# A two-layer graph network on one core: message parts made before the scatter, table clearing split over two queues

## What was changed

A row of the message table becomes 49 f32 words instead of 33: three bf16 parts of 32 features, and the place as two bf16. The parts are made in the message stage: VectorE multiplies into PSUM, ScalarE copies out part one, VectorE subtracts, ScalarE copies out part two, VectorE subtracts again. The last stage feeds TensorE straight from the loaded rows and has four load buffers instead of two; ScalarE has no work left in it. In the first block SyncE still clears the edge table, while ScalarE's queue clears the message table and the table of g, ahead of the sign passes; the wait for these stores stands at the end of the ranking block.

```diff
-    m2_all = nc.dram_tensor("messages_by_bucket", [T2 * P + GI * P * J3, D + 1], F32).ap()
+    m2_all = nc.dram_tensor("messages_by_bucket", [T2 * P + GI * P * J3, MW], F32).ap()      # MW = 49
...
+            def clear(eng, tables, signal):
+                n = 0
+                for table in tables:
+                    flat = table.rearrange("(p a) w -> p (a w)", p=P)
+                    for at in range(0, flat.shape[1], 3200):
+                        m = min(3200, flat.shape[1] - at)
+                        eng.dma_start(flat[:, at:at + m], zeros[:, 0:m]).then_inc(signal, 16)
+                        n += 1
+                return n
...
                 # first block, SyncE
-                    for table in (r3, m2, gx):
-                        (the same loop, on s_fill)
+                    n = clear(sp, (r3,), s_fill)
...
                 # first block, ScalarE
                     act.wait_ge(s_split, 2)
+                    act.wait_ge(s_zero, 1)
+                    cleared.append(clear(act, (m2, gx), s_fill2))
                     for h in range(1, HB):
                         ...
                         act.activation(signs[h % 4][:], hi_d[:, 0:IT1], ACT.Sign, bias=above[:, h:h + 1], scale=1.0,
                                        accum_out=nsign[:, h:h + 1]).then_inc(s_sign, 1)
...
                     make_row(IT1 - 1, (IT1 - 1) % 2, (IT1 - 1) // 2)        # ranking block, ScalarE
+                    act.wait_ge(s_fill2, 16 * cleared[0])
...
                 # message stage, VectorE
-                            dve.tensor_copy(ms[j][:, :, D], rec[j][:, :, W_LO_D]).then_inc(s_mm, 1)
+                            dve.tensor_copy(part_of[j][:, :, 3 * D:3 * D + 2], rec[j][:, :, W_LO_D].unsqueeze(2).broadcast_to([P, J3, 2])).then_inc(s_mm, 1)
...
-                            dve.tensor_tensor(ms[j][:, :, 0:D], ge[j][:], pw[:, j, :].unsqueeze(2).broadcast_to([P, J3, D]),
+                            dve.tensor_tensor(pmsg[j % 2][:], ge[j][:], pw[:, j, :].unsqueeze(2).broadcast_to([P, J3, D]),
                                               ALU.mult).then_inc(s_mm, 1)
...
+                            dve.wait_ge(s_q1, n + 1)
+                            dve.tensor_tensor(prest[j % 2][:], pmsg[j % 2][:], part_of[j][:, :, 0:D], ALU.subtract).then_inc(s_mm, 1)
+                            dve.wait_ge(s_q2, n + 1)
+                            dve.wait_ge(s_mm, n * MP + (MP * GI + 7))
+                            dve.tensor_tensor(part_of[j][:, :, 2 * D:3 * D], prest[j % 2][:], part_of[j][:, :, D:2 * D],
+                                              ALU.subtract).then_inc(s_mm, 1)
...
                 # message stage, ScalarE
+                            act.copy(part_of[j][:, :, 0:D], pmsg[j % 2][:]).then_inc(s_q1, 1)
...
+                            act.copy(part_of[j][:, :, D:2 * D], prest[j % 2][:]).then_inc(s_q2, 1)
...
                 # last stage
-                mr = [sb(f"mr{b}", [P, J2, D + 1]) for b in range(2)]
+                mr = [sb(f"mr{b}", [P, J2, MW]) for b in range(4)]
+                rows_b = [m[:].bitcast(BF16) for m in mr]
...
                         dve.wait_ge(s_ldn[b], i * 16 + 16)
-                        dve.wait_ge(s_p1, it + 1)
-                        dve.tensor_tensor(rest[b][:], mr[b][:, :, 0:D], parts[b][:, 0], ALU.subtract).then_inc(s_r1, 1)
-                        dve.wait_ge(s_sum, it + 1)
+                        dve.wait_ge(s_sum, it + 3)
...                      (the one-hots, from rows_b instead of key_n)
-                        dve.wait_ge(s_p2, it + 1)
-                        dve.tensor_tensor(parts[b][:, 2], rest[b][:], parts[b][:, 1], ALU.subtract).then_inc(s_p3, 1)
...
-                (all of ScalarE's program in this stage)
...
                         pe.wait_ge(s_on, it + 1)
-                        pe.wait_ge(s_p3, it + 1)
                         hold(pe)
                         for u in range(J2):
                             for k in range(3):
-                                last = pe.matmul(acc[:, bass.ds(regs[u // RUN] * D, D)], on[b][:, u, :], parts[b][:, k, u, :],
+                                last = pe.matmul(acc[:, bass.ds(regs[u // RUN] * D, D)], on[b % 2][:, u, :], rows_b[b][:, u, k * D:(k + 1) * D],
                                                  start=False, stop=False, skip_group_check=True)
```

More of the change, by code:

```diff
@@ L51 @@
 K1 = 17
+MW = 49
 def up(a, b):
@@ L193, in gnn_program @@
             part_b = sb("part_b", [P, P], BF16)
+            zeros = sb("zeros", [P, 3200])
             lo_s = sb("lo_s", [P, IT1 + 1, J1], BF16)
@@ L225, in gnn_program @@
             s_zero = sem("zeros_made")
-            s_fill = sem("tables_cleared")
+            s_fill = sem("records_cleared")
+            s_fill2 = sem("messages_and_g_cleared")
+            def clear(eng, tables, signal):
[7 more added lines that the diff above has]
+                return n
+            cleared = []
             s_oh_v = sem("onehots_by_vector")
@@ L246, in gnn_program @@
                 plt = [pb(f"low_keys_psum{b}", [P, LT, P], BF16) for b in range(2)]
-                zeros = sb("zeros", [P, 3200])
                 one_fill = sb("one_fill", [P, NCH // P])
@@ L260, in _ @@
                     sp.wait_ge(s_zero, 1)
-                    n = 0
-                    for table in (r3, m2, gx):
[L263 to L267, removed]
+                    n = clear(sp, (r3,), s_fill)
                     sp.dma_start(flags.rearrange("(p a) w -> p (a w)", p=P), one_fill[:]).then_inc(s_fill, 16)
@@ L1354, in gnn_program @@
             s_gc = sem("g_spread_copied")
-            s_mm = sem("message_parts_made")
+            s_mm = sem("message_work_of_vector")
+            s_q1 = sem("first_parts_made")
+            s_q2 = sem("second_parts_made")
             s_ms = [sem(f"messages_scattered{r}") for r in range(GI)]
@@ L1373, in gnn_program @@
                 ge = [sb(f"g_of_rows{r}", [P, J3, D]) for r in range(GI)]
-                ms = [sb(f"ms{r}", [P, J3, D + 1]) for r in range(GI)]
+                ms = [sb(f"ms{r}", [P, J3, MW]) for r in range(GI)]
                 ix = [sb(f"ix{r}", [P, J3], I32) for r in range(GI)]
@@ L1384, in gnn_program @@
                 pw = pb("weights_psum", [P, GI, J3])
+                pmsg = [pb(f"messages_psum{b}", [P, J3, D]) for b in range(2)]
+                prest = [pb(f"message_rests_psum{b}", [P, J3, D]) for b in range(2)]
+                part_of = [m[:].bitcast(BF16) for m in ms]
                 pgb = pb("pgb", [P, GI, P])
                 block = c8.enter_context(nc.Block())
-                MP = 6
+                MP = 8
                 def message_groups(eng, spread, rows):
@@ L1484, in rows @@
                             dve.tensor_copy(ix[j][:], rec[j][:, :, W_POS_D].bitcast(I32)).then_inc(s_mm, 1)
-                            dve.tensor_copy(ms[j][:, :, D], rec[j][:, :, W_LO_D]).then_inc(s_mm, 1)
+                            dve.tensor_copy(part_of[j][:, :, 3 * D:3 * D + 2], rec[j][:, :, W_LO_D].unsqueeze(2).broadcast_to([P, J3, 2])).then_inc(s_mm, 1)
                             dve.wait_ge(s_ge[j], g * 16 + 16)
                             dve.wait_ge(s_mm, n * MP + (MP * GI + 1))
-                            dve.tensor_tensor(ms[j][:, :, 0:D], ge[j][:], pw[:, j, :].unsqueeze(2).broadcast_to([P, J3, D]),
+                            dve.tensor_tensor(pmsg[j % 2][:], ge[j][:], pw[:, j, :].unsqueeze(2).broadcast_to([P, J3, D]),
                                               ALU.mult).then_inc(s_mm, 1)
-                            dve.wait_ge(s_mm, n * MP + (MP * GI + MP - 1))
+                            dve.wait_ge(s_mm, n * MP + (MP * GI + 4))
                             dve.tensor_tensor(ix[j][:], ix[j][:], fx[j][:], ALU.add).then_inc(s_mm, 1)
+                            dve.wait_ge(s_q1, n + 1)
[4 more added lines that the diff above has]
+                                              ALU.subtract).then_inc(s_mm, 1)
                     message_groups(dve, spread, rows)
@@ L1511, in spread, with parts_of_rows @@
                                           gc[b][0:NT, t, :].rearrange("c (q d) -> c q d", d=D)).then_inc(s_gst[b], 16)
-                    message_groups(act, spread, lambda g, b, i: None)
+                    def parts_of_rows(g, b, i):
+                        for j in range(GI):
+                            n = g * GI + j
+                            act.wait_ge(s_mm, n * MP + (MP * GI + 5))
+                            act.copy(part_of[j][:, :, 0:D], pmsg[j % 2][:]).then_inc(s_q1, 1)
+                            act.wait_ge(s_mm, n * MP + (MP * GI + 7))
+                            act.copy(part_of[j][:, :, D:2 * D], prest[j % 2][:]).then_inc(s_q2, 1)
+                    message_groups(act, spread, parts_of_rows)
                     for b in range(2):
@@ L1558, in _ @@
                         pool.wait_ge(s_ms[j], 16 * J3 * NGR)
-            s_ldn = [sem(f"messages_loaded{b}") for b in range(2)]
```

(37 more changed lines are left out.)

## The computation

```python
h = relu(layernorm(x))
for _ in range(4):                                    # layer one
    msg = einsum('eij,ej->ei', (edge_attr @ W_bond + b_bond).reshape(-1, 32, 32), h[dst])
    h = gru_cell(segment_sum(msg, src), h)
x = x + h
h = relu(layernorm(x))                                # layer two
deg = segment_sum(ones, dst);  dis = where(deg > 0, rsqrt(deg), 0)
norm = dis[src] * edge_weight * dis[dst]
out = x + segment_sum(h[src] * norm[:, None], dst)
```

## Where the time went without the edit

| what | value |
| --- | --- |
| profiled execution, its own time | 27438.27 us |
| span of its trace | 27436.4 us |
| granted TensorE clock, mean over the span | 0.689 |
| busy: PE, DVE, ACT, POOL | 45%, 38%, 17%, 72% |
| scatter of the messages (L1553, POOL) | 3420 instructions, 959 ns each, 1042.5 us of issue between them |
| clearing stores of the message table (L266) | 1600 KB each, 38.5 us from issue to landing |
| loads of the last stage (L1590) | 220 of 264 KB, 2.7 us from issue to landing |

### Its profile

The page is one execution under the profiler, slowest core; times in us unless marked ns, Lnnn a source line. Parts: engine busy times, 40 slices in busy tenths (PEclk is TensorE's granted clock), DMA queues, the critical chain, the costliest instruction groups (busy, mean ns, idle before and its releaser), DMA issues. The chain is left out here.

```text
span 27436.4 us, 248655 instructions
## 1 busy us (share of the span) xinstructions
PE 12427.5 (45%) x67848; PEld 9422.6 (34%) x67849; DVE 10410.5 (38%) x18376; ACT 4650.5 (17%) x9970; POOL 19768.7 (72%) x20823
## 2 busy tenths in 40 slices
PE   6666664555555455555455555545555530000004
PEld 5444442334343334334334434333433420000004
DVE  9999995333323333333333333333333330000007
ACT  5333332111111111111111111111111110000004
POOL 2777777777777777777677777777777767777771
PEclk6777776777777677777677777767777755555555
DMA  5323232111111111111111111111111111111113
GB/s 206 92 94 95 92 94 52 29 28 28 28 28 27 28 28 29 29 28 28 26 28 28 28 28 29 27 28 29 28 28 28 28 34 44 45 45 44 44 41 91
DMA packets 1814384, 1246.56 MB, mean 45 GB/s; under 512 B 1182629, under 2 KB 1744754, under 8 KB 1789679
## 3 DMA queue, kind: packets, MB, share of 16 engines
q1 hardware_dynamic: 583936, 850.03, 10.2%
q0 software_dynamic: 666016, 324.92, 8.1%
q10 hardware_dynamic: 564300, 70.11, 1.6%
HBM read 957.69 MB, written 285.80 MB: 45 GB/s over the span
## 5 line engine op out<-in xcount | busy, mean ns | idle before, releaser
L1087 POOL DMA_INDIRECT h_rows<-h_table,rec x13680 | 12906.9, 943 | 4242.4 <-issue 4124.1
L1276 PE MATMUL outer<-a_masked,h_by_quarter 128*128 128x136 f32 x27360 | 5300.3, 367 | 8600.8 <-DVE h_by_quarter L1131 8600.8
L1276 PEld LDWEIGHTS outer<-a_masked,h_by_quarter 128*128 128x128 f32 x27360 | 4985.4, 268 | 9067.6 <-issue 9067.4
L1322 ACT COPY outer_sums<-outer 128x408 f32<-128x408 f32 x4560 | 2276.2, 499 | 14768.4 <-PE outer L1276 14266.0
L1131 DVE TENSOR_TENSOR h_by_quarter<-h_rows,gates 128x1920 f32<-128x1920 f32 x912 | 1964.7, 2154 | 6778.8 <-DMA h_rows<-h_table,rec 6778.8
L1553 POOL DMA_INDIRECT messages_by_bucket<-ms,ix x3420 | 3278.1, 959 | 1063.4 <-issue 1042.5
L843 POOL DMA_INDIRECT edges_by_node<-row,place x3125 | 2992.3, 958 | 958.7 <-issue 952.9
L1241 PE MATMUL msg_psum<-outer_sums,w_bond_blocks 128*128 128x480 f32 x7752 | 3466.1, 593 | 0.0
L1124 DVE TENSOR_TENSOR a_masked<-rec,gates 128x2040 f32<-128x2040 f32 x912 | 2074.6, 2275 | 3658.0 <-PE outer L1276 3636.8
L1241 PEld LDWEIGHTS msg_psum<-outer_sums,w_bond_blocks 128*128 128x128 f32 x7752 | 1550.6, 211 | 1369.6 <-issue 1369.6
L1535 PE MATMUL pgb<-ident_f,gsp_by_chunk_of_tile 128*120 128x128 f32 x228 | 61.6, 426 | 3845.4 <-DVE gsp_by_chunk_of_tile L1473 3845.4
(11 more groups left out here) (275 smaller groups left out, 12618.6 us busy)
## 6 DMA issues: line engine op xcount, KB each, us to landing
h_rows<-h_table,rec POOLq DMA_INDIRECT x13680, 2.4
key_row<-source_keys SPq DMA_DIRECT2D x125, 1600.0 KB
rec<-edges_by_node SPq DMA_DIRECT2D x1140, 157.5 KB, 2.2
low_key_row<-source_low_keys SPq DMA_DIRECT2D x126, 800.0 KB
carry_flags<-carry_flags SPq DMA_DIRECT2D x285, 240.0 KB
mr<-messages_by_bucket SPq DMA_DIRECT2D x220, 264.0 KB, 2.7
messages_by_bucket<-zeros SPq DMA_DIRECT2D x36, 1600.0 KB, 38.5
chunk_sums<-scan_t ACTq DMA_DIRECT2D x912, 60.0 KB
```

The lines of the kernel that those rows point to most:

```text
L1087: pool.indirect_dma_start(out=hb[j][:, u, :], out_offset=None, in_=ht, in_offset=bass.IndirectOffsetOnAxis(ap=rec[j][:, u, W_DST:W_DST + 1 ...
L1276: last = pe.matmul(pt[(j * NB + g) % RING][:, at:at + KC], hq[j % 2][:, u, :, :].rearrange("p q d -> p (q d)"), am[j % 2][:, u, :, :].rear ...
L1322: act.copy(ts[b][:, :, at:at + w].rearrange("p k (u c) -> p u k c", c=CPT), pt[(j * NB + g) % RING][:, 0:GPB * KC].rearrange("p (u k c) -> ...
```

## Forecast, written ahead of the run

Three stages, three limits: ScalarE's store issue in the first block, GpSimd's scatters in the message stage, TensorE replacing VectorE in the last. 27437 + 163 + 3 - 130 = 27473 us; predicted 27475 us, range 27390 to 27560 us.

## Timing with the edit

Change in run time: +0.42%.

The changed kernel takes 27551.34 us (median of 8 runs, 27548.55 to 27554.22) against 27436.52 us (8 runs, 27435.04 to 27438.73): 115 us more, a ratio of 1.0042 with a 95% interval of 1.0031 to 1.0053. The profiled execution took 27550.7 us, with a span of 27548.9 us.

The account below looks back on a forecast made before the run.

Parts of the forecast that it names:

- who pays for an issue: First block: stores issued every 4.0 us, landing 38 us later, hold their issuer, now ScalarE, with about ten in flight.
- the slack: First block: VectorE counted until about 437 us and had 107 us to spare over ScalarE.
- the end of the hold: First block: ScalarE's stores issued until about 320 us, sign passes then run to 600 us, VectorE waits about +163 us.
- the last stage: VectorE's 2.60 us a piece gives way to TensorE's period of 2.0 us; gives back about 130 us (57 to 220).
- the message stage: GpSimd's scatters run without a gap, splitting takes some 4 us on engines with room; about 3 us at its start.
- The sum: Whole kernel: 27437 + 163 + 3 - 130 = 27473 us, predicted as 27475 us.

Follow-up runs that it names:

- the move alone: Kernel before, 33-word rows and old last stage kept, but ScalarE issues the stores clearing the message table and g ahead of its sign passes: 27573.18 us.
- the rest alone: Changed kernel with the stores clearing the message table and g put back in SyncE's queue, all else kept: 27345.98 us, ratio 0.9967.

## Review

### Why the prediction was right, and where its terms were off

**The main cause.** The kernel became slower, by 115 us, because the stores that clear the tables were given to ScalarE ahead of its sign passes. ScalarE was held in issuing 63 stores of mostly 1600 KB, from 48 to 364 us, its 280 us of passes ended at 643 us, and VectorE, done with its counting at 437 us, waited 205.7 us for their sums. With these stores back in SyncE's queue and nothing else altered, the changed kernel took 27346 us instead of 27551 us; with the move alone, the kernel before went from 27435 to 27573 us.

**Right: who pays for an issue.** The prediction read from the even spacing of SyncE's stores, 4.0 us each and 38 us from issue to landing, that an issuer can get only some ten stores ahead of the drain. That held on the other queue: ScalarE was held as SyncE had been. It issued 11 stores in 83.4 us (7.6 us each) while both queues were draining, each landing 78 us after its issue, and 8 in 31.9 us (4.0 us each) from 297 us on, when SyncE's were through. The total was about 425 GB/s whether one queue issued or two. The ten stores are no fixed number, though: from 260 us on a store of ScalarE landed some 25 us after its issue, which makes six in flight (an estimate from 25 us and 4.0 us). What sets this number no run here shows. The Trainium skill, in "DMA: Bandwidth & Descriptors", section "Issuing engines are not separate DMA queues", says that DMAs begun on several engines run on the same 16 DMA engines, and that a second issuer saves only the sequencer's time, "which is usually small relative to the DMA itself". The trace agrees on the first half (425 GB/s before and after). It differs on the second: the issuing of 63 stores held ScalarE for 316 us, from 48 to 364 us, and the last of their transfers ended near 400 us.

**Right: the slack.** ScalarE had 108 us to spare before (329.6 against 437.6 us). The hold of 314 us ate that and left 206 us on the path.

**Mis-sized: the end of the hold, 320 us predicted and 364 us measured.** The spacing of 4.0 us was right, its sum was not. SyncE's 23 stores ended at 94.6 us before the change, and 63 more at 4.0 us each would end at 347 us; with the stores back in SyncE's queue they were issued until 345.1 us. So some 26 of the 44 us were in the prediction's own figures. The other 18 us go with three stores that it left out, the flags and the two key tables (2.8 MB). In a single queue they came last and took SyncE from 345 to 363 us; with two queues they went ahead of ScalarE's last stores (139 to 155 us). Either way all was issued at 363 to 364 us, with 4.6 MB (one queue) and 6.4 MB (two) still to land. No run takes these three stores away, so this second share is argued. The term was +206 us instead of +163 us.

**Mis-sized: the last stage, 130 us predicted and 94 us measured.** The mechanism was right: VectorE's 2.60 us of work no longer set the pace, and TensorE did. About a third of the miss is the old period (2.54 us measured from piece to piece over the stage; with 2.60 us and the forecast 2.0 us the gain would have been 132 us, with 2.54 us it is 119 us). The other two thirds are the new one: 2.0 us in three pieces of four as forecast, but 2.4 us in each fourth, behind the loop's end, 2.11 us in the mean. What stands between TensorE's pieces is the reading of the four addresses: with the registers read once, ahead of the loop (a kernel that adds all products to the first piece's sums), the gap between two pieces vanished, and with the stores in SyncE's queue the kernel went from 27346 to 27263 us. With two load buffers instead of four it took 27590 us, 244 us more; the prediction did not weigh the buffers at all.

**Right: the message stage.** The five steps of splitting went into room that VectorE and ScalarE had. GpSimd waited 23.1 us for its first rows instead of 21.0 us, and 3420 scatters of 196-byte rows took 4318 us, those of 132-byte rows 4320 us.

**The sum.** 27437 + 206 + 1 - 94 = 27550 us, against the 27475 us forecast. Both mis-sized terms erred to the same side, by 43 and by 36 us. The measured time lies within the range of 27390 to 27560 us, but only 9 us from its upper end: the direction and the stage that pays were foreseen, while the rise was three times the forecast one (115 against 38 us), so the range held by its width. The likeliest outcome by the stated chances, within 0.2% (0.46), did not come; the measured +0.42% fell to the next one, slower by over 0.2% (0.42).

**Two halves that don't add.** The move alone cost 138 us, and the rest alone gained 89 us, yet together they cost 115 us. The wider rows make 17 more stores, which SyncE issues at no cost; when ScalarE issues them, its passes begin 70 us later (at 364 instead of 293 us).

### What to carry to other kernels

Large stores were not free for the engine that issued them: after the first ones it advanced at the pace of the drain, 4.0 us for each 1600 KB. So give them to an engine with nothing to do, or set them behind the work that another engine waits for (no run here tried that), and work out the hold from all stores on every queue. When work is taken off the engine that sets the pace, look for what fills the gaps of the next one (here the register reads), and for what it now holds longer (here the load buffers). Parts of a change that each look simple can meet in one resource; measure them apart before keeping them together.

### What the runs showed of the hardware that was not expected

The pace of one queue depends on the other: the 23 stores of the edge table took SyncE 68 us to issue when it was alone and 113 us beside ScalarE's queue, and their time from issue to landing went from 36.4 to 69.9 us, at the same total rate. With four addresses to read per piece TensorE stood still for 0.55 us between pieces, beside 1.46 us of products; with the reading taken out two pieces ran without a gap. Where the loop closes the gap was 0.95 us, and no run parts the loop's share of it from the reading's. The number of stores in flight was not the same all along: about ten while they landed 38 us (one queue) or 78 us (two queues) after their issue, about six when ScalarE's queue was left alone. And 128 scattered rows of 196 bytes cost GpSimd 958 ns, as did rows of 132 bytes.
